# Attention, convolution and whitening kernel: pivot roots by logarithms on ScalarE, and the first half of the results in two pieces

**Profile.** How to read it: one execution, slowest core, us unless ns; L and a number is a source line. 1 busy time by engine, 2 the same in 40 slices (tenths; PEclk the granted TensorE clock), 3 DMA queues, 4 the chain that set the end, 5 groups by cost and what they waited for, 6 DMA issues and landing times.

```text
span 72.2 us, 1590 instructions
## 1 busy us (share of the span) xinstructions
PE 61.5 (85%) x516; PEld 35.5 (49%) x520; DVE 50.4 (70%) x132; ACT 46.7 (65%) x137; POOL 27.3 (38%) x68
## 2 busy tenths in 40 slices
PE   5999865669998999997857999899997999999910
PEld 2253631334553536352523575387855887664400
DVE  0039799587787778786997546999679996277440
ACT  0600599939898998989995931991048995435440
POOL 7002408830574839472023074284051730006300
PEclk9999999999999999999999999999999999999997
DMA  0989820000000000000000000000000000000025
GB/s 3 246 242 259 298 94 0 0 0 0 0 0 0 14 0 0 0 5 5 0 0 0 9 0 0 0 0 0 9 0 0 0 0 0 9 0 0 0 90 201
DMA packets 2167, 2.67 MB, mean 37 GB/s; under 512 B 368, under 2 KB 1520, under 8 KB 2160
## 3 DMA queue, kind: packets, MB, share of 16 engines
q1 hardware_dynamic: 1872, 2.39, 10.6%
q10 hardware_dynamic: 288, 0.20, 0.8%
HBM read 2.06 MB, written 0.52 MB: 36 GB/s over the span
## 4 chain that ended last, share of the span: by engine, by line
PE 65%; ACT 10%; DVE 8%; POOL 8%; issue 5%; POOLq 0%
PE bank L597 14%; PE bank L753 13%; PE bank L697 9%; ACT bank L465 7%; PE bank L607 7%; PE bank L631 4%; PE bank L678 3%; PE bank L742 3%; PE bank L617 2%; PE bank L778 2%; DVE cut L910 2%; PE bank L663 2%; PE bank L668 2%; POOL cut L354 2%; POOL cut L351 2%
## 5 line engine op out<-in xcount | busy, mean ns | idle before, releaser
L465 ACT ACTIVATE bank<-bank,negmax 128x256 f32<-128x256 f32 x32 | 14.3, 446 | 1.2 <-DVE negmax L900 1.0
L597 PE MATMUL bank<-const-bfloat16-1.0 128*128 128x512 bf16 x47 | 13.2, 418 | 1.0 <-PEq L1187 0.8
L900 DVE TENSOR_REDUCE negmax<-bank 128x2 f32<-128x512 f32 x16 | 10.3, 683 | 1.3 <-PE bank L647 1.3
L753 PE MATMUL bank<-conv_in,taps 128*64 128x256 f16 x144 | 9.4, 279 | 0.6 <-DVE conv_in L1005 0.6
L478 ACT ACTIVATE probs<-bank 128x512 f32<-128x512 f32 x16 | 8.6, 589 | 0.6 <-PE bank L668 0.5
L697 PE MATMUL bank<-probs,vt 128*64 128x256 f32 x64 | 8.8, 391 | 0.0
L753 PEld LDWEIGHTS bank<-conv_in,taps 128*64 128x64 bf16 x144 | 7.4, 109 | 2.3 <-issue 1.2
L597 PEld LDWEIGHTS bank<-const-bfloat16-1.0 128*128 128x128 bf16 x51 | 5.1, 107 | 6.7 <-issue 2.5
L910 DVE TENSOR_SCALAR cut<-bank,prm 128x256 f32<-128x256 f32 x8 | 3.8, 481 | 6.2 <-PE bank L607 6.2
L607 PE MATMUL bank<-x,aw 128*128 128x256 f32 x16 | 6.6, 500 | 0.0
L364 POOL TENSOR_TENSOR shift<-negmax,lntot 128x4 f32<-128x4 f32 x8 | 1.6, 203 | 13.0 <-ACT lntot L470 12.8
(11 more groups left out here) (134 smaller groups left out, 106.6 us busy)
## 6 DMA issues: line engine op xcount, KB each, us to landing
cw<-conv_w SPq DMA_DIRECT2D x2, 288.0 KB, 4.5
x<-x_in SPq DMA_DIRECT2D x4, 128.0 KB, 2.7
out<-res SPq DMA_DIRECT2D x2, 256.0 KB, 2.2
kst<-consts SPq DMA_DIRECT2D x1, 428.0 KB, 5.6
aw<-attn_w ACTq DMA_DIRECT2D x1, 128.0 KB, 2.5
aw<-attn_w SPq DMA_DIRECT2D x1, 128.0 KB, 3.2
half<-select SPq DMA_DIRECT2D x1, 96.0 KB, 2.7
kst<-consts SPq DMA_DIRECT2D x1, 64.5 KB, 3.0
```

Of the source, the lines that this page charges most:

```text
L465: nc.scalar.activation(part, part, ACT.Exp, bias=negmax[:, i % 2, n:n + 1], accum_out=total[:, i % 2, n:n + 1]).then_inc(total_out, 1)
L597: mm(bank[:], filler, filled, start=True, stop=True)
L753: last = mm(img(pb_conv[n][q][lanes(g), 0:N]), taps[n][:, k, :], conv_in[n][g][:, q, dy:dy + H, dx:dx + W], start=(k == 0), stop=(k == TAP ...
L900: ve.tensor_reduce(negmax[:, i % 2, g * CH:(g + 1) * CH], pb_s[(2 * i + g) % 3][:].rearrange("p (t n) -> p t n", t=CH), AX.X, ALU.max, neg ...
```

**Old kernel.**

| what | value |
|---|---|
| time, median of 2 runs | 73.55 us (73.38 to 73.72) |
| the profiled execution's own time | 73.95 us |
| its span | 72.2 us |
| its granted TensorE clock, mean | 0.994 of full speed |
| TensorE (matmul) busy | 61.5 us, 85% |
| VectorE busy | 50.4 us, 70% |
| ScalarE busy | 46.7 us, 65% |
| GpSimd busy | 27.3 us, 38% |

**Task.**

```python
xq = jnp.transpose(x.reshape(B, 4, Cq, H, W), (1, 0, 2, 3, 4))
mean = xq.mean(axis=(1, 3, 4))
xc = xq - mean[:, None, :, None, None]
perm = jnp.transpose(xc, (2, 0, 1, 3, 4)).reshape(Cq, 4, N)
cov = jnp.einsum('cqn,cpn->cqp', perm, perm) / N
A = cov + EPS * jnp.eye(4, dtype=x.dtype)
L = jnp.linalg.cholesky(A)
U = jnp.swapaxes(L, -1, -2)
z = jax.scipy.linalg.solve_triangular(U, perm, lower=False)
...
out = jnp.einsum('pqc,qbchw->pbchw', weight, z) + bias[:, None, :, None, None]
```

**Change tried.** The powers on GpSimd are replaced by logarithms of the pivots, a running sum weighted by lane, and one exponential, all on ScalarE, placed between the centrings of three quarters; the fourth quarter's centring goes to GpSimd. In the second and third elimination step the product no longer waits for the reciprocal, which is applied in the last operation of the step. `hot` enters the coefficients directly. The first pair of output banks is made in two pieces of 128 columns, in banks of their own; the second pair is one piece.

```diff
@@ -183,9 +183,8 @@
         means = sb("means", [P, Q])
         zc = sb("zc", [P, FREE])
         dd = sb("dd", [P, Q, Q])
-        root = sb("root", [P, 2])
-        root2 = sb("root2", [P, 1])
-        hot01 = [sb(f"hot01{n}", [P, Q]) for n in range(2)]
+        lnp = sb("lnp", [P, Q])
+        lnroot = sb("lnroot", [P, Q - 1])
         tt = sb("tt", [P, Q, 2 * Q])
         upd = sb("upd", [P, Q, 2 * Q])
         inv = sb("inv", [P, Q - 1])
@@ -204,7 +203,8 @@
         pb_e = banks[5]
         pb_yt = banks[4:6]
         pb_gram = banks[1]
-        pb_out = pb_conv[1]
+        pb_out = [[banks[n] for n in ns] for ns in ((6, 7), (4, 5), (2, 0))]
+        PIECES = ((0, slice(0, P)), (0, slice(P, N)), (2, slice(0, N)))
         pb_warm = banks[6]
         pb_q = banks[0]
         pb_mean = banks[7]
@@ -329,8 +329,8 @@
             sp.dma_start(kst[:, K_FIRST:], consts[:, K_FIRST:]).then_inc(kst_in, 16)
             for k in range(2):
 
-                sp.wait_ge(res_act, k + 1)
-                sp.wait_ge(res_dve, k + 1)
+                sp.wait_ge(res_act, k + 2)
+                sp.wait_ge(res_dve, k + 2)
                 sp.dma_start(out[:, 2 * k * N:2 * (k + 1) * N].rearrange("p (a n) -> p a n", a=2),
                              res[:, 2 * k:2 * (k + 1)]).then_inc(stored, 16)
             sp.wait_ge(stored, 16 * 2)
@@ -424,16 +424,9 @@
                                             padded(conv_in[n][1], lanes(1), q), ALU.subtract).then_inc(lo1_out, 1)
             pool.wait_ge(lo1_out, 2 * (PAIRS - 1))
 
-            expo = [kst[:, K_EXPO + q:K_EXPO + q + 1] for q in range(Q)]
-            pivot = tt[:].rearrange("p i r -> p (i r)")[:, ::2 * Q + 1]
-            pool.wait_ge(pivot_out, 1)
-            nc.gpsimd.tensor_tensor(root[:], pivot[:, 0:2], kst[:, K_EXPO:K_EXPO + 2], ALU.pow).then_inc(root_out, 1)
-            pool.wait_ge(root_out, 1)
-            pool.wait_ge(pivot_out, 2)
-            nc.gpsimd.tensor_tensor(root2[:], pivot[:, 2:3], expo[2], ALU.pow).then_inc(root2_out, 1)
-            pool.wait_ge(root2_out, 1)
-            pool.wait_ge(pivot_out, 3)
-            nc.gpsimd.tensor_tensor(piv[:], pivot[:, 3:4], expo[3], ALU.pow).then_inc(piv_out, 1)
+            pool.wait_ge(dmean_out, 1)
+            last = quarter(PAIRS - 1)
+            nc.gpsimd.tensor_scalar(zc[:, last], yc[:, last], dmean[:], 1.0, ALU.add, ALU.mult).then_inc(zc_pool, 1)
 
         @block.scalar
         def _(act):
@@ -556,23 +549,47 @@
             act.wait_ge(sum_mm, 1)
             nc.scalar.activation(dmean[:], pb_bias[:, 0:1], ACT.Identity, scale=-2.0 / NTOT).then_inc(dmean_out, 1)
             act.wait_ge(dmean_out, 1)
-            for q in range(2):
+            def centred(q):
+
                 nc.scalar.activation(zc[:, quarter(q)], yc[:, quarter(q)], ACT.Identity,
                                      bias=dmean[:]).then_inc(zc_out, 1)
 
-            act.wait_ge(root_out, 1)
-            for n in range(2):
-                if n:
-                    act.wait_ge(hot_out, 1)
-                nc.scalar.activation(hot01[n][:], hot01[0][:] if n else hot, ACT.Identity,
-                                     scale=root[:, n:n + 1]).then_inc(hot_out, 1)
-            for q in range(2, PAIRS):
-                nc.scalar.activation(zc[:, quarter(q)], yc[:, quarter(q)], ACT.Identity,
-                                     bias=dmean[:]).then_inc(zc_out, 1)
-
-            for k in range(0, PAIRS, 2):
-                act.wait_ge(fin_mm, k + 1)
-                nc.scalar.activation(res[:, k], pb_out[k][:, 0:N], ACT.Identity,
+            expo = [kst[:, K_EXPO + q:K_EXPO + q + 1] for q in range(Q)]
+            pivot = tt[:].rearrange("p i r -> p (i r)")[:, ::2 * Q + 1]
+
+            def log_of_pivot(j):
+
+                if j == 0:
+                    act.wait_ge(a_out, 1)
+                else:
+                    act.wait_ge(pivot_out, j)
+                nc.scalar.activation(lnp[:, j:j + 1], pivot[:, j:j + 1], ACT.Ln).then_inc(lnp_out, 1)
+                act.wait_ge(lnp_out, j + 1)
+
+            def log_of_roots(j):
+
+                log_of_pivot(j)
+                if j == 0:
+                    nc.scalar.activation(lnroot[:, 0:1], lnp[:, 0:1], ACT.Identity,
+                                         scale=expo[0]).then_inc(lnroot_out, 1)
+                else:
+                    nc.scalar.activation(lnroot[:, j:j + 1], lnp[:, j:j + 1], ACT.Identity, scale=expo[j],
+                                         bias=lnroot[:, j - 1:j]).then_inc(lnroot_out, 1)
+                act.wait_ge(lnroot_out, j + 1)
+
+            centred(0)
+            log_of_roots(0)
+            centred(1)
+            log_of_roots(1)
+            centred(2)
+            log_of_roots(2)
+            log_of_pivot(3)
+            nc.scalar.activation(piv[:], lnp[:, 3:4], ACT.Exp, scale=expo[3],
+                                 bias=lnroot[:, 2:3]).then_inc(piv_out, 1)
+
+            for n, (k, cols) in enumerate(PIECES):
+                act.wait_ge(fin_mm, 2 * n + 1)
+                nc.scalar.activation(res[:, k, cols], pb_out[n][0][:, cols], ACT.Identity,
                                      bias=prm[:, P_BIAS3:P_BIAS3 + 1]).then_inc(res_act, 1)
 
         @block.tensor
@@ -853,13 +870,16 @@
             keep_warm(WARM[5])
             pe.wait_ge(fw_out, 1)
             weights = final_w[:].rearrange("p q j -> p (q j)")
-            for k in range(0, PAIRS, 2):
-                pe.wait_ge(zc_out, k + 2)
+            for n, (k, cols) in enumerate(PIECES):
+                pe.wait_ge(zc_out, 3 if k else 2)
+                if k:
+                    pe.wait_ge(zc_pool, 1)
                 for g in range(G):
                     for half_out in range(2):
-
-                        last = mm(pb_out[k + g][lanes(half_out), 0:N], weights[lanes(g)],
-                                  zc[lanes(g), quarter(k + half_out)], start=True, stop=True)
+                        at = (k + half_out) * N
+
+                        last = mm(pb_out[n][g][lanes(half_out), cols], weights[lanes(g)],
+                                  zc[lanes(g), at + cols.start:at + cols.stop], start=True, stop=True)
                     last.then_inc(fin_mm, 1)
 
         @block.vector
@@ -1098,7 +1118,8 @@
             dve.wait_ge(w3_set, 1)
 
             rep = pb_small[:, R_COL:R_COL + Q * Q].rearrange("p (i r) -> p i r", i=Q)
-            step(ve.tensor_tensor(tt[:, :, 0:Q], rep, dd[:], ALU.subtract))
+            ve.tensor_tensor(tt[:, :, 0:Q], rep, dd[:], ALU.subtract).then_inc(a_out, 1)
+            dve.wait_ge(a_out, 1)
 
             def products(j):
 
@@ -1114,23 +1135,23 @@
             for j in range(1, Q - 1):
                 below, some, row, lij = products(j)
                 dve.wait_ge(pivot_out, j)
-                step(ve.reciprocal(inv[:, j:j + 1], tt[:, j, j:j + 1]))
-                step(ve.scalar_tensor_tensor(some, row, inv[:, j:j + 1], lij, ALU.mult, ALU.mult))
-                ve.tensor_tensor(below, below, some, ALU.subtract).then_inc(pivot_out, 1)
+                ve.scalar_tensor_tensor(some, row, -1.0, lij, ALU.mult, ALU.mult).then_inc(dve_step, 1)
+                ve.reciprocal(inv[:, j:j + 1], tt[:, j, j:j + 1]).then_inc(dve_step, 1)
+                steps[0] += 2
+                dve.wait_ge(dve_step, steps[0])
+                ve.scalar_tensor_tensor(below, some, inv[:, j:j + 1], below,
+                                        ALU.mult, ALU.add).then_inc(pivot_out, 1)
             dve.wait_ge(pivot_out, Q - 1)
-            dve.wait_ge(hot_out, 2)
-            dve.wait_ge(root2_out, 1)
-
-            step(ve.scalar_tensor_tensor(prod[:], tt[:, :, Q:2 * Q].rearrange("p i r -> p r i"), root2[:],
-                                         hot01[1][:].unsqueeze(1).to_broadcast([P, Q, Q]), ALU.mult, ALU.mult))
+            step(ve.tensor_tensor(prod[:], tt[:, :, Q:2 * Q].rearrange("p i r -> p r i"),
+                                  hot.unsqueeze(1).to_broadcast([P, Q, Q]), ALU.mult))
             step(ve.tensor_reduce(coef[:], prod[:], AX.X, ALU.add))
             dve.wait_ge(piv_out, 1)
             ve.scalar_tensor_tensor(final_w[:], kst[:, K_MASKJ:K_MASKJ + C].rearrange("p (q j) -> p q j", q=Q),
                                     piv[:], coef[:].unsqueeze(2).to_broadcast([P, Q, CJ]),
                                     ALU.mult, ALU.mult).then_inc(fw_out, 1)
-            for k in range(1, PAIRS, 2):
-                dve.wait_ge(fin_mm, k + 1)
-                ve.tensor_scalar(res[:, k], pb_out[k][:, 0:N], prm[:, P_BIAS3:P_BIAS3 + 1], None,
+            for n, (k, cols) in enumerate(PIECES):
+                dve.wait_ge(fin_mm, 2 * n + 2)
+                ve.tensor_scalar(res[:, k + 1, cols], pb_out[n][1][:, cols], prm[:, P_BIAS3:P_BIAS3 + 1], None,
                                  ALU.add).then_inc(res_dve, 1)
```

(4 more changed lines are left out.)

**Forecast.** ScalarE's ordered program of centrings and roots, 3.66 us to piv, was taken to delay the last products past the fillers' end: 73.55 + 0.75 for that delay - 0.12 for the pieces, about 74.15 us, range 73.5 to 74.6.

**After the run.** New time over old: 1.0093, so slower.

The changed kernel took 74.45 us (median, 74.02 to 76.01, 15 runs) against 73.92 us for the kernel before, timed beside it (median, 14 runs). The ratio is 1.0093, 95% interval 1.0061 to 1.0124: it is slower by 0.69 us (0.0093 x 73.92), with 0.45 to 0.92 us as the interval. Both medians are over all runs, while the ratio compares only the fast runs of the two kernels, without those that lie over 1.5% above the fastest. The profiled execution took 74.42 us, with a span of 72.6 us (72.2 before) and a granted clock of 1.0 throughout.

What follows compares the result with a forecast made beforehand.

Steps and rivals of the forecast that it cites:

- The floor: Start of the last products: fillers end at 67.74 us, final_w at 67.69; earlier final_w brings nothing with fifteen fillers, later delays.
- The length of ScalarE's program: ScalarE from 64.45 us: terms sum to 3.66 us, piv at 68.1, last products at about 68.5, 0.75 us later.
- the three centrings: ScalarE's program: three centrings at 0.45 us, half of the pair's 0.91, 1.35 us in all.
- The three small scalings: ScalarE's program: three small scaled activations at 0.30 us each, 0.89 us in all.
- The exponential: ScalarE's program: the exponential with scale and bias from tiles, about 0.35 us.
- the four logarithms: ScalarE's program: four logarithms at 0.205 us each, 0.82 us in all.
- The waits: ScalarE's program: eight waits on its own results at 0.03 us each, 0.25 us in all.
- The pieces: Result operations: first 128-column results start some 0.25 us sooner, but three operations instead of two; gain 0.1 to 0.15 us.
- The elimination: On VectorE: it keeps three operations per pivot, loses only a wait and no longer decides; no size given.
- The clock and the tables: Whole kernel: the clock should hold and no table load should appear, as the kernel before loads a table once.
- The way to the other side: ScalarE: small activations overlap neighbours, piv by 67.3 us, fillers set the start, only pieces count: 73.4 us; no separate chance.
- The time: Whole kernel: 74.15 us, range 73.5 to 74.6; chances 0.02 faster by over 2%, 0.93 within, 0.05 slower by over 2%.

**Why the prediction was right about ScalarE's chain, and wrong about its length and about the pieces.**

**The main cause.** The change put the centrings of three quarters and the eight small activations for the roots into one ordered ScalarE program, and that program became what `final_w`, the scaled weights of the last products, waits for. In the profile after, ScalarE is busy from 64.23 us, the start of the first centring, to 67.93 us with no gap over 0.03 us; `final_w` follows, and the last products start 4.13 us after the centring starts, against 3.29 us before. With the centrings of two quarters left out they started after 3.38 us; with a fourth centring put into the program, after 4.52 us. With the logarithms taken out and the rest of the change kept, they started after 3.31 us and the kernel took 0.9966 of the time before (0.9916 to 1.0016). So 0.75 us of the 0.84 us is two 256-column centrings that stand ahead of work that is waited for; before, ScalarE did two of its four centrings behind its share of the roots, while GpSimd was still raising the last pivots. With these two centrings moved to GpSimd instead of left out, the products started after 3.70 us (the kernel took 1.0039 of the time before, 1.0002 to 1.0076), since three of VectorE's operations in the elimination then took 0.34, 0.42 and 0.41 us instead of 0.18, 0.24 and 0.17, and ScalarE waited for the pivots.

**The floor.** The prediction said that an earlier `final_w` could gain nothing, since the fifteen filler products and `final_w` ended within 0.05 us of each other (67.74 and 67.69 us). This is borne out as far as it was reached: with the logarithms out, the chain of waits goes back through the fillers alone, for 3.29 us. No run tried fewer fillers, so what an earlier `final_w` would bring with them shortened is open.

**The length of ScalarE's program.** This step had the right mechanism and too small a size. The prediction added the program up to 3.66 us, from the start of the first centring to `piv`, the exponential's result, and had the last products 0.75 us later than before. Measured: 3.70 us (64.23 to 67.93) and 0.84 us. The 3.66 came close because misses cancelled. Too small: the three centrings were taken at 0.45 each, half of a pair that overlaps, and stand in the chain with 0.51 each, 0.18 more in all. The three small scalings were taken at 0.30 each, the length of the old scaling with one factor from a tile; two of them also have a bias from a tile and took 0.40 in the chain, 0.21 more in all. The exponential took 0.40 instead of 0.35, a figure taken from an activation that reads a bank. Too large: three of the four logarithms stand directly behind a centring and showed only 0.10 us of their 0.19 in the chain, as they overlap it, so the four take 0.51 instead of 0.82. The waits are seven and not eight, and 0.16 us in all instead of 0.25. The rest of the miss is behind `piv`: from its end to the products the forecast had 0.38 us and the trace shows 0.43 (67.93 to 68.36), of which 0.09 us is the way from ScalarE to VectorE.

On the terms the Trainium skill, page "ScalarE: Activation LUTs", section "What ACT_TABLE_LOAD costs", says that an activation with immediate scale and bias has a fixed part of 186 ns, that each operand read through a per-lane pointer adds about 93 ns, and that neighbours overlap by about 93 ns. The trace agrees within 16 ns: 191 ns for the logarithm, 294 for the scaling with one pointer, 388 with two, and 0.10 us of overlap between a centring and the logarithm behind it.

**The pieces.** This step failed in its mechanism. It said that the results of 128 columns start about 0.25 us sooner and that 0.12 us of it reaches the end. The first result did start sooner, 0.49 us after the products start instead of 0.70. But the last one ended 1.68 us after it in both kernels: before, two results of 0.46 us ran behind 0.73 us of products; now one result of 0.48 us runs behind 1.17 us of products. Splitting the first half let the results catch up with TensorE, and the last products became the limit. With the pieces undone in the changed kernel the timed ratio to the kernel before was the same 1.0093, and the last result ended 1.67 us after the products start. The traces put the first store 0.08 us sooner with the pieces and the end of the span 0.08 us closer to the start of the products (4.27 us instead of 4.35), which is near the size forecast, but it comes through the store and the timings can't confirm it.

**The elimination.** The forecast that VectorE keeps three operations per pivot, loses only a wait and decides nothing held: `coef`, the sums that VectorE forms from the eliminated tableau for `final_w`, was there at 66.64 us, 1.38 us before `final_w` could start. The last pivot came 1.99 us after the centring starts instead of 2.07, none of it on the path. With the reordered elimination and no centring on GpSimd it came after 1.83 us; the 0.16 us between is the first operation of the elimination, which took 0.34 us beside GpSimd's centring instead of 0.18.

**The clock and the tables.** The granted clock was 1.0 in the profile after, and ScalarE loaded one table in the whole kernel, as before, and none from the first centring on. Both as forecast.

**The way to the other side.** The prediction named one way to a faster kernel: the small activations overlap their neighbours, so that `piv` is there by 67.3 us. Here they overlapped only where they use nothing of the neighbour's result. Each scaling needs its logarithm, and it started 0.02 to 0.03 us after that had ended. Even with two centrings gone, `piv` took until 67.29 us, 2.95 us after the centring started, while the powers on GpSimd had it 2.85 us after (67.30 - 64.45). So the logarithms bring `piv` no sooner than the powers did.

**The time.** 74.15 us was forecast from a base of 73.55, 0.60 us slower; the base timed beside the changed kernel was 73.92, and the measured loss is 0.69 us (0.45 to 0.92). The forecast put the likeliest case at slower by 0.8% and, by its chances, within 2%; the loss is that small, but its interval excludes no change, so it is a real slowdown and not a draw. The sum was short because the delay was 0.09 us longer than its terms.

**What to carry to other kernels.**

Before moving a step of a serial chain to another engine, write down that engine's whole ordered program over the stretch: an instruction that fills idle time before can stand in the path afterwards, and here two centrings of 0.51 us did. Bulk work on such an engine belongs behind the last small operation that others wait for, or on an engine whose own work it doesn't disturb; no run here tried the first of these with the logarithms kept. When two things end together, here fillers and weights, shortening one of them is worth nothing and lengthening it is paid in full.

**What the runs showed of the hardware.**

Beside a centring on GpSimd, VectorE's small operations ended with GpSimd's. With three centrings on GpSimd, each 1.39 / 3 = 0.46 us long and starting at 65.94 us, they end at about 66.40, 66.87 and 67.33 us; VectorE's three operations with two inputs from the same memory ended at 66.44, 66.90 and 67.34 us, at 0.34, 0.42 and 0.41 us instead of 0.18, 0.24 and 0.17. The next operation, the reciprocal, took its usual 0.15 us. In the changed kernel the one centring on GpSimd ends at 64.84 us, and the one VectorE operation beside it ends at 64.87 us after 0.34 us instead of 0.18. The Trainium skill, page "SBUF — State Buffer", section "SBUF: two separate sides", describes a port pair that the two engines share as an exclusive lock held for the whole instruction, which a VectorE operation with two such inputs also needs when GpSimd's operation reads that memory. Beside the centrings the traces agree, as the ends coincide and the operations are not merely slowed in proportion.

Beside GpSimd's powers they don't. These read the same memory too, yet no VectorE operation was held. The first two lines are from the kernel without the logarithms, the third is the same VectorE operation in the changed kernel, with GpSimd idle:

```profile
64.84 0.70 POOL L431 TENSOR_TENSOR root<-tt,kst 128x2 f32<-128x2 f32 x1 [6.79 <-DVE tt L1114]
65.01 0.23 DVE L1123 SCALAR_TENSOR_TENSOR tt<-upd,inv,tt 128x12 f32<-128x12 f32 x1
```

```profile
65.46 0.23 DVE L1142 SCALAR_TENSOR_TENSOR tt<-upd,inv,tt 128x12 f32<-128x12 f32 x1
```

It took 0.23 us in both, although the power ran from 64.84 to 65.54 us around it. So a long entry of GpSimd in the profile does not by itself mean that VectorE is held; what differs between the powers (one or two columns) and the centrings (256 columns) is not shown here.
